# A recommender tower on eight cores: seven instead of six row gathers ahead of a pause, and warm matmuls hung on earlier gathers

**Profile.** How to read it: one execution, slowest core, us unless ns; L and a number is a source line. 1 busy time by engine, 2 the same in 40 slices (tenths; PEclk the granted TensorE clock), 3 DMA queues, 4 the chain that set the end, 5 groups by cost and what they waited for, 6 DMA issues and landing times.

```text
span 197.8 us, 2944 instructions; the slowest of 8 cores (195.5 to 197.8 us)
## 1 busy us (share of the span) xinstructions
PE 185.7 (94%) x844; PEld 142.3 (72%) x844; DVE 148.3 (75%) x458; ACT 102.0 (52%) x325; POOL 133.4 (67%) x144
## 2 busy tenths in 40 slices
PE   6893599999998999999999999999999999999995
PEld 2692278785646777777867777787888888887994
DVE  6769114189968989897998999799989989984001
ACT  5714319364433654565655636575566566693011
POOL 4737799958626586768877585888778788883000
PEclk9999697999999999999999999999999999999999
DMA  6999101788727800009993000000000000000000
GB/s 112 262 341 338 34 2 47 191 199 220 180 74 157 183 10 2 3 13 201 327 319 127 2 3 0 0 0 0 0 5 0 0 0 2 0 5 2 0 0 3
DMA packets 4879, 16.63 MB, mean 84 GB/s; under 512 B 1504, under 2 KB 2066, under 8 KB 4383
## 3 DMA queue, kind: packets, MB, share of 16 engines
q1 hardware_dynamic: 3950, 16.23, 29.8%
q0 software_dynamic: 480, 0.12, 0.8%
q10 hardware_dynamic: 432, 0.07, 0.2%
HBM read 16.00 MB, written 0.43 MB: 83 GB/s over the span
## 4 chain that ended last, share of the span: by engine, by line
PE 88%; DVE 5%; issue 3%; DMA 2%; POOL 1%; ACT 0%
PE y_ps L874 17%; PE y_ps L878 17%; PE y_ps L875 17%; PE x_ps L847 11%; PE y_ps L929 5%; PE g_ps L889 4%; PE y_ps L753 4%; DVE acc L719 3%; PE y_ps L837 2%; PE y_ps L781 2%; DMA l_right<-in_tbl,ids_sb 2%; PE y_ps L765 1%; PE y_ps L809 1%; POOL l_right L425 1%; DVE products L678 1%
## 5 line engine op out<-in xcount | busy, mean ns | idle before, releaser
L543 ACT ACTIVATE scaled<-y_ps,x_t 128x128 f32<-128x128 f32 x256 | 73.1, 370 | 58.9 <-PE y_ps L878 58.2
L719 DVE SCALAR_TENSOR_TENSOR acc<-y_ps,x_t,acc 128x128 f32<-128x128 f32 x336 | 93.1, 340 | 9.8 <-PE y_ps L878 9.5
L457 POOL TENSOR_TENSOR scaled<-scaled 128x512 f32<-128x512 f32 x48 | 62.0, 1291 | 32.6 <-ACT scaled L543 31.4
L874 PE MATMUL y_ps<-w_hi,x_hi 128*128 128x512 f32 (+1 forms) x160 | 74.1, 463 | 0.4 <-ACT x_hi L533 0.3
L878 PE MATMUL y_ps<-w_hi,x_lo 128*128 128x512 f32 (+1 forms) x160 | 61.8, 387 | 0.5 <-DVE x_lo L684 0.5
L875 PE MATMUL y_ps<-w_lo,x_hi 128*128 128x512 f32 (+1 forms) x160 | 61.8, 386 | 0.0
L874 PEld LDWEIGHTS y_ps<-w_hi,x_hi 128*128 128x128 f32 x160 | 30.1, 188 | 11.1 <-issue 2.7
L875 PEld LDWEIGHTS y_ps<-w_lo,x_hi 128*128 128x128 f32 x160 | 30.1, 188 | 10.1 <-issue 4.8
L878 PEld LDWEIGHTS y_ps<-w_hi,x_lo 128*128 128x128 f32 x160 | 30.0, 188 | 7.1 <-DVE x_lo L684 1.2
L847 PE MATMUL x_ps<-products,w_sb 117*128 117x512 f32 (+1 forms) x56 | 26.0, 545 | 0.8 <-DVE products L678 0.7
L678 DVE TENSOR_TENSOR products<-l_left,l_right 117x512 f32<-117x512 f32 (+1 forms) x28 | 24.9, 891 | 0.0
(11 more groups left out here) (126 smaller groups left out, 161.1 us busy)
## 6 DMA issues: line engine op xcount, KB each, us to landing
l_right<-x_rows SPq DMA_DIRECT2D x6, 546.0 KB
w_sb<-in_w SPq DMA_DIRECT2D x1, 2496.0 KB, 15.3
g_sb<-in_w SPq DMA_DIRECT2D x2, 512.0 KB
l_right<-x_rows SPq DMA_DIRECT2D x3, 312.0 KB
l_right<-x_rows SPq DMA_DIRECT2D x3, 273.0 KB
g_sb<-in_w SPq DMA_DIRECT2D x1, 768.0 KB
x_place<-in_wt SPq DMA_DIRECT2D x1, 768.0 KB, 7.9
g_sb<-in_w SPq DMA_DIRECT2D x1, 704.0 KB
```

Source lines behind the costliest of these rows:

```text
L457: nc.gpsimd.tensor_tensor(total, total, scaled[:, k, n, :], ALU.add).then_inc(pool_step, 1)
L543: end = nc.scalar.activation(scaled[:, g % 2, i, m * H:(m + 1) * H], y_ps[:, (NBANK * g + n) % YRING, m * H:(m + 1) * H], ACT.Copy, scale= ...
L719: nc.vector.scalar_tensor_tensor(into, y, x, into, ALU.mult, ALU.add).then_inc(stepped, 1)
L874: mm(out, hi, w1_hi[:, cols], start=True, stop=False)
```

**Old kernel.**

- time, median of 3: 200.04 us (199.33 to 200.45)
- time of the profiled execution: 199.57 us
- its span on the slowest core: 197.8 us (195.5 to 197.8 over the cores)
- PE (TensorE matmul) busy: 185.7 us, 94%
- DVE (VectorE) busy: 148.3 us, 75%
- POOL (GpSimd) busy: 133.4 us, 67%
- ACT (ScalarE) busy: 102.0 us, 52%

**Task.**

```python
def reference(dense_ctx, ids, tbl_0, ..., tbl_38, W_top1, b_top1, W_top2, b_top2, W_top3, W0, b0, W1, b1, W2, b2):
    # 39 tables of rows of 16 numbers: 24 of them small (1000 or 1250 rows), 15 big (12500 or 125000 rows)
    e = jnp.stack([tbl_0[ids[:, 0]], tbl_1[ids[:, 1]], ..., tbl_38[ids[:, 38]]], axis=1)   # (1024, 39, 16)

    def _cin_layer(X0, Xi, W, b):
        Wr = W.reshape(H, F0_, Fi)
        return jnp.einsum('hjk,bjd,bkd->bhd', Wr, X0, Xi) + b[None, :, None]
    Xi, res = e, []
    for W, b in ((W0, b0), (W1, b1), (W2, b2)):        # H = 128 each
        Xi = _cin_layer(e, Xi, W, b)
        res.append(Xi.sum(axis=2))
    z = jnp.concatenate(res, axis=1)
    h = jnp.concatenate([z, dense_ctx], axis=1)
    h = jnp.maximum(h @ W_top1 + b_top1, 0.0)
    h = jnp.maximum(h @ W_top2 + b_top2, 0.0)
    return h @ W_top3
```

**Patch.** Three constants or arguments change. Seven gathers go out ahead of the pause and eight behind it, instead of six and nine. The two warm matmuls of 512 columns wait for the gathers with the numbers 7 and 8 (counted from 0, in order of issue) instead of 8 and 9, and the last warm matmul, still behind gather 12, has 128 columns (the default width) instead of 256.

```diff
-GATHERS_AHEAD = 6
+GATHERS_AHEAD = 7
 ANSWERED = 3
...
-WARM_ROWS = (9, 10)
+WARM_ROWS = (8, 9)
...
             for n in WARM_ROWS:
                 pe.wait_ge(gathered[n - 1], 16)
                 warm(1, y_ps[:, 0, :], N)
             pe.wait_ge(gathered[12], 16)
-            warm(1, y_ps[:, 0, :], 2 * H)
+            warm(1, y_ps[:, 0, :])
```

**Predicted.** TensorE is almost never idle from 37 us on, so the start of the embedding tile's turning was taken to set the time: 200.04 - 1.25 + 0.15 for partial cases = 198.9 us, range 198.1 to 200.0 us.

**Outcome.** New time over old: 1.0144, so slower.

The changed kernel takes 203.01 us (median of 6, 202.69 to 203.43), the kernel before beside it 200.25 us: ratio 1.0144, 95% interval 1.0114 to 1.0175. It is slower by 2.8 us.

A forecast was written before the change was run, and what follows sets the result against it.

The forecast's parts named there:

- one gather moves into the pause, and the last is issued earlier: On GpSimd: the seventh gather fits into the idle pause, so the last is issued 1.25 us earlier, at 22.4 us.
- the turning starts 1.3 us earlier: On TensorE: the embedding tile's turning, at 26.17 us before, follows the last gather and moves up with its 1.25 us.
- early warm matmuls are harmless: Ahead of the turning: warm matmuls start at 19.6 to 21 us and end by 24.5 us, out of the way.
- The case that they still start near 22 us: Bulk loads delay the landing; warm matmuls end near 25.6 us, only 0.3 to 0.4 us won, about 199.7 us; chance a quarter.
- the way to a slower kernel: TensorE idles before the turning; turning and spreading run at half clock, losing 2.5 us, about 201.3 us; slower: chance 0.08.

**Why the prediction was wrong.**

The forecast was 198.9 us, a gain of 0.6%; the kernel took 203.01 us against 200.25 us, a loss of 1.4%, outside the range of 198.1 to 200.0 us.

**The main cause.** The warm matmuls (work on zeros that nobody reads, ahead of the turning, the transposes of the embedding tile) moved: the change hung the two wide ones, of 512 columns, on gathers one earlier in the row. With the rows alone put back the kernel ran at 0.9967 of the time before (0.9928 to 1.0006). With the rows alone moved in the kernel before it took 203.08 us (median of 4) against 200.44 us. What the moved rows do shows in the clock: some cores then keep half clock, fully busy, through the turning and layer 0. On the slowest core the wide warm matmuls were over at 23.41 us, the last rows were still on their way, TensorE was idle for 1.62 us, and the turning started at half clock, which lasted until 38 us. From the turning to layer 1 it needed 14.72 us; the eight cores before needed 9.67 to 11.18 us. With twice the wide warm matmuls and nothing else changed they needed 9.65 to 11.16 us, and the kernel took 200.76 us.

**Right for a core, absent from the average: one gather moves into the pause, and the last is issued earlier.** Forecast was 1.25 us earlier, at 22.4 us. With the seventh gather ahead of GpSimd's pause as the only change, the last went out at 21.56 us on average over the eight cores, before at 22.38 us: 0.8 us earlier, and the median span of a core fell as much (196.4 us over 64 spans, before 197.2 us over 200). In the whole change the average was 22.37 us, as on two cores the pause ended only at 15.9 us. That the slowest core after issued its last gather at 22.27 us and the slowest before at 23.62 us compares two different cores, and that it fits the forecast is luck.

**Wrong in size: the turning starts 1.3 us earlier.** The forecast read this off one core, on which the warm matmuls had ended 0.24 us ahead of the turning. (Of their time there about three quarters was at half clock, not two thirds.) On six of the eight cores before they ended just when the turning started, with no idle time between, so those matmuls held it up rather than the last gather. Core 5 before:

```profile
21.10 4.61 PE L753 MATMUL y_ps<-h 128*128 128x512 f32 x6 [4.69 <-DMA l_right<-in_tbl,ids_sb]
25.64 1.27 PE L806 MATMUL x_ps<-eye,l_right 16*39 16x16 f32 x16
```

Over the eight cores the turning started at 25.91 us on average before and at 25.40 us after: 0.5 us, not 1.3. In the metric even that doesn't show: with the seventh gather alone the ratio is 1.0014 (0.9973 to 1.0056).

**The step that failed: early warm matmuls are harmless.** They were forecast to start at 19.6 to 21 us and end by 24.5 us. On the slowest core the wide ones did (20.25 to 23.41 us), and the last, narrow one ran from 25.03 to 25.83 us; on four of the eight cores all had ended by 24 us. (The case that they still start near 22 us, to which the forecast gave a quarter, came on the two cores with the late pause, at 21.82 and 21.96 us.) The forecast took that as "out of the way". But they are there for TensorE's clock, and the forecast's sum counted nothing for losing it. The same mechanism stood in the prediction as the way to a slower kernel, with a chance of 8% and a price of 2.5 us, as if half clock lasted 5.6 us up to layer 0. On the slowest core it lasted 12 us, through layer 0 as well: up to layer 0 the way took 8.86 us instead of 5.57 us, and from there to layer 1 5.86 us instead of 4.11 us, 5.0 us together against a core with full clock from the turning on (3.6 us against the slowest core before, which took 11.13 us for the whole way).

**What the idle time explains, and what it doesn't.** Seven kernels with these warm matmuls were profiled, the two compared here and five that have only some of the changes or a variation of them, 56 cores in all. On 40 of them TensorE was idle for less than 0.6 us between the first of the wide warm matmuls and the turning: 22 went from the turning to layer 1 in 9.64 to 9.70 us, 16 in 10.9 to 11.6 us, two in over 14 us. On the 16 with more idle time none took less than 10.8 us, and four took over 14 us. So idle time goes with the loss. But it isn't needed for it (one core with no gap ahead of the turning took 15.34 us), and it isn't enough (cores idle for 1.43 and 1.45 us took 11.1 us). Nor must the turning start at half clock: on core 3 after the change the clock was 1.00 as the turning began and 0.50 from 28 us on, and that core took 14.07 us.

**Missed: eight cores draw, and the slowest counts.** The prediction read one core. After the change only a third of the cores lose: 15 of 48 spans reach 200 us, their mean granted clock 0.955 against 0.978 for the others, and the fastest core of the profiled execution fell from 195.5 to 194.2 us. But each of the six executions had at least one such core, so each took 202.7 to 203.4 us. In the kernel before, beside the experiments, it was 5 of 200 and 0 of 72 spans. If the cores draw independently, a chance of some 30% per core makes 94% for the slowest of eight. That a whole kernel's time hardly spread (202.69 to 203.43 us) says nothing on how much its cores do.

The Trainium skill, "TensorE: Matmul & The Clock Gate", part 1, says that the number of matmuls at the low clock after a start differs from run to run of one kernel, as the monitor of TensorE's activity isn't in step with it. The traces show such a spread from core to core: without any warm matmul all cores had the same work after 8.2 to 10.2 us of idle time, and four were at full clock by about 30 us, four only at 36 to 40 us; the length of the idle time doesn't order them.

**The narrower last matmul** has at most a small share: with its 256 columns back, the kernel still took 203.27 us (median of 10) and 25 of 80 core spans reached 200 us. The ratio, over five of the ten executions, is 1.0075 (1.0029 to 1.0122), so a share isn't excluded.

**Open.** Why one core gets full clock back at 30 us and another with the same program at 38 us isn't settled; the length of the idle time doesn't order the cores (idle for 1.45 us: full clock at about 32 us; for 0.88 us: not before 36 us). Which property of the moved rows does the harm, the idle time ahead of the turning or the moment at which the warm matmuls run, isn't separated by any run: doubling them changed both. Why the pause ended late on two cores after the change isn't settled either; with spans of 198.7 and 198.6 us they weren't the slowest.

**What to carry to other kernels.**

Work that only keeps TensorE's clock up is not out of the way when it ends early. When its release or the wait behind it moves, try its length anew so that it reaches up to the real work, and look at the granted clock of the stretch behind it: in these runs an idle time of 0.6 us or more went with a longer stretch on every core, though closing the gap didn't protect every core. On several cores read such a stretch core by core, before and after; the page of one core hides both which wait ends last on the others and how many of them sit at half clock. A slow path that one core in three takes is the rule for the slowest of eight.

**What the runs showed of the hardware.**

- TensorE can stay at 1.2 GHz while it is busy without a gap: 26 to 38 us at 0.50 with 2.00 of 2.00 us busy in each stretch shown, after an idle time of 1.62 us. Before the change such a stretch on cores 4 and 5 ended at about 30.4 us, with no idle time ahead of it. With 256 columns in the last warm matmul it lasted past 36 us on a core with no gap ahead of the turning.
- The price of half clock is no factor of two here: on core 5 the twelve transposes of L809 took 2.78 us at half clock after the change and 1.53 us at full clock with the wide warm matmuls doubled. The fourteen matmuls of layer 0 (L837), of which the last 1.6 us ran at full clock again, took 5.24 against 3.29 us, and the way from the turning to layer 1 14.72 against 9.68 us.
- The clock can fall within busy time: with the wide warm matmuls doubled core 6 had full clock at 30 us and 0.50 at 34 to 36 us, TensorE busy for 2.00 of 2.00 us. After the change core 3 had 1.00 at 24 to 26 us, as it started the turning after 0.88 us of idle time, and 0.50 at 28 to 30 us.
